# Two-layer conditioned transformer: probability-value product in split f16, row maximum subtracted partly by TensorE

## The edit

The values and the transposed probabilities are split into f16 high and low parts and multiplied in three f16 products (high x high, high x low, low x high) in place of one f32 product. ScalarE still copies the transposed probabilities to f32, and then makes the high part; GpSimd subtracts it for the low part. ScalarE evicts the values as the high part, VectorE subtracts for the low part. In units 0, 1, 2, 4, 5, 6 of layer 0's groups and 1, 3, 5, 7 of layer 1's, the row maximum is rounded to bf16 and subtracted inside PSUM by a matmul with minus the identity, and the exponential reads PSUM; in the other units VectorE subtracts as before.

```diff
-        self.vbd = sb("values", [P, TG, PAIRS * 2 * VC], F32)
+        self.vbd = sb("values", [P, TG, 2, PAIRS * 2 * VC], F16)
...
+        FOLDED = ((0, 1, 2, 4, 5, 6), (1, 3, 5, 7))[layer]
...
+            def probs_split(s, u):
...
+                pool.tensor_tensor(pt[u % 4][:, 1, :], pt32[:, u % 4, :], pt[u % 4][:, 0, :],
+                                   ALU.subtract).then_inc(s_tl, 1)
...
                 for u in range(UG):
                     if u == 4 and s.has_next2:
                         shift(s.g + 2)
+                    probs_split(s, u)
...
-            def v_copy(n, w, h):
+            def v_hi(n, w, h):
...
-                act.wait_ge(s_sub, UG * g + u + 1)
                 p = m.scores[:, u % 2, :]
+                if u in FOLDED:
+                    act.wait_ge(s_sub, shifts(g, u + 1)[0])
+                    if positive(UG * g + u - 1):
+                        act.wait_ge(s_tfull, UG * g + u - 1)
+                    ps = m.psum[:, S_BANK[u % 2], :]
+                else:
+                    act.wait_ge(s_vsub, shifts(g, u + 1)[1])
+                    ps = p
...
+            def probs_hi(s, u):
+                n = UG * s.g + u
+                act.wait_ge(s_t32, n + 1)
+                if positive(n - 3):
                     act.wait_ge(s_out, n - 3)
-                act.activation(pt32[:, u % 4, :], m.psum[:, T_BANK, :], ACT.Copy).then_inc(s_t32, 1)
+                act.activation(pt[u % 4][:, 0, :], pt32[:, u % 4, :], ACT.Copy).then_inc(s_th, 1)
...
                 if positive(UG * g + u - 1):
-                    pe.wait_ge(s_sub, UG * g + u - 1)
+                    if (u - 2) % UG in FOLDED:
+                        pe.wait_ge(s_prob, UG * g + u - 1)
+                    else:
+                        pe.wait_ge(s_vsub, shifts(g, u - 1)[1] if u else shifts(g, 0)[1] - (UG - 1 not in FOLDED))
...
+            def less_max(g, u):
+
+                pe.wait_ge(s_max, UG * g + u + 1)
+                pe.matmul(m.psum[:, S_BANK[u % 2], :].rearrange("p (a k) -> p a k", k=SEQ), m.negb[:, :],
+                          m.mxb[:, u % 2, :].unsqueeze(2).to_broadcast([P, 2 * HP, SEQ]), start=False, stop=True,
+                          skip_group_check=True).then_inc(s_sub, 1)
...
-                pe.wait_ge(s_t32, n + 1)
+                pe.wait_ge(s_tl, n + 1)
...
-                    last = pe.matmul(out, pt32[:, u % 4, p * P:(p + 1) * P],
-                                     m.vbd[:, t, pair * 2 * VC:(pair + 1) * 2 * VC], start=True, stop=True)
+                    for i, (ph, vh) in enumerate(((0, 0), (0, 1), (1, 0))):
+                        last = pe.matmul(out, pt[u % 4][:, ph, p * P:(p + 1) * P],
+                                         m.vbd[:, t, vh, pair * 2 * VC:(pair + 1) * 2 * VC],
+                                         start=(i == 0), stop=(i == 2))
...
                     probs_t(s, u)
+                    unit = ahead(s, u, 1)
+                    if unit and unit[1] in FOLDED and not (s.first and u == 0):
+                        less_max(*unit[:2])
                     unit = ahead(s, u, 2)
                     if unit:
                         scores(*unit)
...
+            def v_lo(n, w, h):
+                ps = full(w).rearrange("p (t a c) -> p t a c", t=2, a=PAIRS)
+                dve.wait_ge(s_vh, 2 * n + h + 1)
+                for ab in range(2):
+                    last = dve.tensor_tensor(value_block(h, 1, ab), ps[ab * SEQ:(ab + 1) * SEQ], value_block(h, 0, ab),
+                                             ALU.subtract)
+                last.then_inc(s_vl, 1)
...
-                    if unit:
+                    if unit and unit[1] not in FOLDED:
                         less_max(*unit[:2])
```

More of the change, by code:

```diff
@@ L111, in __init__ @@
         self.mx = sb("row_max", [P, 2, 2 * HP], F32)
+        self.mxb = sb("row_max_bf16", [P, 2, 2 * HP], BF16)
+        self.negb = sb("minus_identity_bf16", [P, P], BF16)
         self.rinv = sb("row_sum_inverse", [P, 2, 2 * HP], F32)
@@ L237, in _ @@
             pool.wait_ge(s_pool, 7)
-            pool.memset(m.vbd[:, :, :].rearrange("p t n -> p (t n)"), 0.0).then_inc(s_pool, 1)
-            v = m.vbd[:, :, :].rearrange("p t (a s c) -> p t a s c", a=PAIRS, s=2)
+            pool.memset(m.vbd[:, :, :, :].rearrange("p t h n -> p (t h n)").bitcast(F32), 0.0).then_inc(s_pool, 1)
+            v = m.vbd[:, :, 0, :].rearrange("p t (a s c) -> p t a s c", a=PAIRS, s=2)
             for ab in range(2):
@@ L362, in _ @@
             dve.tensor_copy(m.identb[:, :], m.identf[:, :])
+            dve.tensor_scalar(m.negb[:, :], m.identf[:, :], -1.0, None, ALU.mult)
             dve.tensor_tensor(m.pick[:, :], m.identf[:, 0:KD], m.identf[:, LO_ROW:LO_ROW + KD], ALU.add)
@@ L593, in attention, with value_block, split_by_act, split_by_pool @@
         t1 = m.tmp[:, :].rearrange("p (k n) -> p k n", k=KD)
-        pt32 = m.wm_h[:, :].bitcast(F32).rearrange("p (b n) -> p b n", b=4)
+        pt32 = m.wm_l[:, :].bitcast(F32).rearrange("p (b n) -> p b n", b=4)
+        pt = [m.pt[:, b] for b in range(2)] + [
+            m.wm_h[:, 4 * HP * P + b * 2 * HP * P:4 * HP * P + (b + 1) * 2 * HP * P].rearrange("p (h n) -> p h n", h=2)
+            for b in range(2)]
+        def value_block(h, part, ab):
+            v = m.vbd[ab * SEQ:(ab + 1) * SEQ, 2 * h:2 * h + 2, part, :]
+            return v.rearrange("p t (a s c) -> p t a s c", s=2, c=VC)[:, :, :, ab, 0:2 * HD]
+        ACT_HI = (0, 1, 2, 3, 4, 5, 6, 7)
+        N_HI = len(ACT_HI)
+        def split_by_act(g, u):
+            return N_HI * g + sum(v <= u for v in ACT_HI)
+        def split_by_pool(g, u):
+            return (UG - N_HI) * g + u + 1 - sum(v <= u for v in ACT_HI)
+        FOLDED = ((0, 1, 2, 4, 5, 6), (1, 3, 5, 7))[layer]
         S_BANK, T_BANK, O_BANK, W_BANK = (0, 1), 2, (4, 7), (3, 5, 6)
@@ L615, in attention @@
         s_max = sem("max_done")
-        s_sub = sem("scores_shifted")
+        s_sub = sem("scores_shifted_by_pe")
+        s_vsub = sem("scores_shifted_by_dve")
         s_prob = sem("probs_ready")
@@ L619, in attention @@
         s_t32 = sem("probs_t_copied")
-        s_v32 = sem("values_copied")
+        s_th = sem("probs_t_hi")
+        s_pth = sem("probs_t_hi_pool")
+        s_tl = sem("probs_t_lo")
+        s_vh = sem("values_hi")
+        s_vl = sem("values_lo")
         s_out = sem("heads_full")
@@ L683, in reader @@
             k = int(use[1])
-            return {"X": (s_scaled, 2 * g + k + 1), "V": (s_v32, 2 * g + k + 1), "Q": (s_ql, 2 * g + k + 1),
+            return {"X": (s_scaled, 2 * g + k + 1), "V": (s_vl, 2 * g + k + 1), "Q": (s_ql, 2 * g + k + 1),
                     "K": (s_kl, 2 * g + k + 1), "O": (s_otl, 2 * g + k + 1), "Y": (s_gate, 2 * g + k + 1),
@@ L698, in read_before, with shifts @@
             return last_reader(before + order[:n], name)
+        def shifts(g, u):
+            pe = sum(v < u for v in FOLDED)
+            return len(FOLDED) * g + pe, (UG - len(FOLDED)) * g + u - pe
         def ahead(s, u, by):
@@ L776, in modulated_lo @@
                                        ALU.subtract).then_inc(s_htl, 1)
+            def probs_split(s, u):
+                n = UG * s.g + u
+                if u in ACT_HI:
+                    pool.wait_ge(s_th, split_by_act(s.g, u))
+                else:
+                    pool.wait_ge(s_t32, n + 1)
+                if positive(n - 3):
+                    pool.wait_ge(s_out, n - 3)
+                if u not in ACT_HI:
+                    pool.tensor_copy(pt[u % 4][:, 0, :], pt32[:, u % 4, :]).then_inc(s_pth, 1)
+                    pool.wait_ge(s_pth, split_by_pool(s.g, u))
+                pool.tensor_tensor(pt[u % 4][:, 1, :], pt32[:, u % 4, :], pt[u % 4][:, 0, :],
+                                   ALU.subtract).then_inc(s_tl, 1)
             def body(s):
@@ L821, in v_copy @@
                 ps = full(w).rearrange("p (t a c) -> p t a c", t=2, a=PAIRS)
-                v = m.vbd[:, 2 * h:2 * h + 2, :].rearrange("p t (a s c) -> p t a s c", a=PAIRS, s=2)
                 for ab in range(2):
-                    r = slice(ab * SEQ, (ab + 1) * SEQ)
-                    last = act.activation(v[r, :, :, ab, 0:2 * HD], ps[r], ACT.Copy)
-                last.then_inc(s_v32, 1)
+                    last = act.activation(value_block(h, 0, ab), ps[ab * SEQ:(ab + 1) * SEQ], ACT.Copy)
+                last.then_inc(s_vh, 1)
             def exp(g, u, parity):
@@ L831, in exp @@
                     act.wait_ge(s_qs, g + 1)
-                act.wait_ge(s_sub, UG * g + u + 1)
                 p = m.scores[:, u % 2, :]
+                if u in FOLDED:
[6 more added lines that the diff above has]
+                    ps = p
                 if not masked:
-                    act.activation(p, p, ACT.Exp, scale=SM_SCALE).then_inc(s_prob, 1)
+                    act.activation(p, ps, ACT.Exp, scale=SM_SCALE).then_inc(s_prob, 1)
                     return
                 v = p.rearrange("p (a s k) -> p a s k", a=HP, s=2)
```

(41 more changed lines are left out.)

## What the kernel has to compute

```python
def _attention(x, Wqkv, Wproj, bproj):
    b, t, c = x.shape
    hd = c // H
    qkv = (x @ Wqkv).reshape(b, t, 3, H, hd).transpose(2, 0, 3, 1, 4)
    q, k, v = (qkv[0], qkv[1], qkv[2])
    scale = hd ** (-0.5)
    scores = jnp.einsum('bhqd,bhkd->bhqk', q, k) * scale
    causal = jnp.tril(jnp.ones((t, t), bool))
    scores = jnp.where(causal, scores, -jnp.inf)
    attn = jax.nn.softmax(scores, axis=-1)
    out = jnp.einsum('bhqk,bhkd->bhqd', attn, v)
    out = out.transpose(0, 2, 1, 3).reshape(b, t, c)
    return out @ Wproj + bproj
mod = jax.nn.silu(condition) @ Wada + bada
sh_a, sc_a, gt_a, sh_m, sc_m, gt_m = jnp.split(mod, 6, axis=1)
xn = _layernorm(x, g1, be1)
xm = xn * (1.0 + sc_a[:, None, :]) + sh_a[:, None, :]
x = x + gt_a[:, None, :] * _attention(xm, Wqkv, Wproj, bproj)
xn = _layernorm(x, g2, be2)
xm = xn * (1.0 + sc_m[:, None, :]) + sh_m[:, None, :]
h = jax.nn.gelu(xm @ W1 + b1, approximate=False)
x = x + gt_m[:, None, :] * (h @ W2 + b2)
```

## Baseline

| what | before |
|---|---|
| median of 3 runs | 1785.04 us (1784.35 to 1787.35) |
| the profiled execution | 1787.64 us, span 1785.5 us |
| busy PE / PEld / DVE / ACT / POOL, share of span | 92% / 61% / 81% / 46% / 22% |
| f32 probability-value matmuls (L983), instructions | 2048 |
| row maxima (L1106), one per unit: in all | 256 |
| row maxima in 200 to 500 us (layer 0 attention) | 91 |
| row maxima in 1000 to 1300 us (layer 1 attention) | 87 |
| f32 copy of transposed probabilities (L849) | 256 x 595 ns |
| exponentials of layer 0 (L840), two per unit | 256 x 503 ns |

### Profiler output for the unedited kernel

One profiled execution on the slowest core, in us unless ns is written; L12 is line 12 of the kernel. 1 busy time (PEld: TensorE's weight loads), 2 busy tenths in 40 slices (PEclk: granted clock), 3 DMA queues, 4 the chain that ended last, 5 costly groups with the idle time before them and its releaser, 6 DMA issues. The chain is left out here.

```text
span 1785.5 us, 35028 instructions
## 1 busy us (share of the span) xinstructions
PE 1646.1 (92%) x11736; PEld 1091.2 (61%) x11736; DVE 1440.4 (81%) x3318; ACT 822.1 (46%) x1451; POOL 398.5 (22%) x368
## 2 busy tenths in 40 slices
PE   4279999999988999999967999999999699999998
PEld 3157788778764544444424878778788344445444
DVE  8668999999977888888755898888888677777775
ACT  2156777777743333332214666666655333223332
POOL 5122232233103311111102133232320111111110
PEclk9689999999998999999987999999999699999999
DMA  9134334334311000000013433324333000000001
GB/s 286 42 72 102 90 71 106 90 72 103 92 40 48 1 1 0 0 0 0 0 28 80 103 72 93 91 67 106 74 85 78 24 13 24 23 23 23 23 23 36
DMA packets 89251, 102.91 MB, mean 58 GB/s; under 512 B 17698, under 2 KB 63588, under 8 KB 89188
## 3 DMA queue, kind: packets, MB, share of 16 engines
q1 hardware_dynamic: 89188, 102.09, 22.8%
HBM read 18.13 MB, written 8.40 MB: 15 GB/s over the span
## 5 line engine op out<-in xcount | busy, mean ns | idle before, releaser
L1379 ACT ACTIVATE stacked_qk<-psum,vectors 128x512 f32<-128x512 f32 x256 | 176.0, 687 | 339.3 <-PE psum L1415 337.3
L983 PE MATMUL psum<-values,mlp_w_hi 128*128 128x66 f32 x2048 | 279.0, 280 | 0.3
L1415 PE MATMUL psum<-modulated,mlp_w_hi 128*128 128x512 f16 x1024 | 264.9, 381 | 8.3 <-DVE mlp_w_lo L531 8.3
L1428 PE MATMUL psum<-stacked_qk,mlp_w_hi 128*128 128x512 f16 x1024 | 268.0, 379 | 0.0
L983 PEld LDWEIGHTS psum<-values,mlp_w_hi 128*128 128x128 f32 x2048 | 250.5, 193 | 0.5 <-issue 0.5
L1106 DVE TENSOR_REDUCE row_max<-psum 128x8 f32<-128x512 f32 x256 | 175.4, 685 | 30.6 <-PE psum L956 28.3
L849 ACT ACTIVATE mlp_w_hi<-psum 128x512 f32<-128x512 f32 x256 | 152.4, 595 | 101.0 <-PE psum L967 99.3
L1525 DVE TENSOR_TENSOR stacked_qk<-stacked_qk 128x512 f16<-128x512 f32 x256 | 177.2, 692 | 8.8
L1114 DVE TENSOR_TENSOR scores<-psum,row_max 128x512 f32<-128x512 f32 x256 | 174.8, 683 | 2.3 <-issue 0.5
L1415 PEld LDWEIGHTS psum<-modulated,mlp_w_hi 128*128 128x128 f16 x1024 | 100.5, 98 | 124.0 <-issue 11.6
L769 POOL TENSOR_TENSOR normed_or_scaled<-normed_or_scaled,modulation 128x512 f32<-128x512 f32 x56 | 57.2, 1043 | 523.8 <-DVE normed_or_scaled L1066 523.8
(11 more groups left out here) (148 smaller groups left out, 2711.4 us busy)
## 6 DMA issues: line engine op xcount, KB each, us to landing
stacked_qk<-split_qk SPq DMA_DIRECT2D x384, 128.0 KB, 2.3
stacked_qk<-split_qk SPq DMA_DIRECT2D x384, 64.0 KB, 2.0
x_tokens<-in_x SPq DMA_DIRECT2D x4, 2048.0 KB, 9.4
out_x<-x_tokens SPq DMA_DIRECT2D x16, 512.0 KB, 2.9
split_qk<-in_L_cond_ada_w SPq DMA_DIRECT2D x1, 1536.0 KB, 12.6
stacked_qk<-in_L_cond_Wada SPq DMA_DIRECT2D x2, 768.0 KB, 10.2
split_qk<-in_L_cond_fc_w SPq DMA_DIRECT2D x1, 1024.0 KB, 5.6
stacked_qk<-in_L_cond_fc_w SPq DMA_DIRECT2D x1, 1024.0 KB, 5.0
```

Source lines behind the costliest of these rows:

```text
L983: last = pe.matmul(out, pt32[:, u % 4, p * P:(p + 1) * P], m.vbd[:, t, pair * 2 * VC:(pair + 1) * 2 * VC], start=True, stop=True)
L1379: act.activation(act32[:, b % NG, :], m.psum[:, b % H_BANKS, :], func, bias=m.vcol(bias1, b), scale=1.0 / MLP_SCALE).then_inc(s_act, 1)
L1415: last = pe.matmul(m.psum[:, b % H_BANKS, :], w_1(w, k, b), m.ht[:, s.parity, h, k, :], start=(i == 0), stop=(i == len(terms) - 1))
L1428: last = pe.matmul(m.psum[:, Y_BANK[fo], :], w_2(w, j, fo), hid[:, h, j, :], start=(j == 0 and i == 0), stop=(j == JM - 1 and i == 2))
```

## Measured

The changed kernel takes 1791.55 us (median of 8 runs, 1790.56 to 1792.2), the kernel before on the same chips 1784.12 us (8 runs, 1781.16 to 1787.35). The profiled execution took 1790.56 us, with a span of 1788.8 us. The mean granted clock of TensorE is 0.962 in both profiled executions, so it has no part in this.

A forecast was written before the change was run, and what follows sets the result against it. TensorE was taken to bound the attention stages: 102 us saved on weight loads less 41 us for its subtractions gives about 61 us, of which some 45 arrive. Forecast 1742 us, range 1703 to 1784.

The forecast's parts named there:

- The forecast of TensorE's need: Attention stages: TensorE's need falls by about 61 us, to 3.03 us a unit in layer 0 and 3.18 in layer 1.
- twelve f16 weight loads: Product of probabilities and values on TensorE: 0.57 us instead of 0.97, saving 0.40 us in each of 256 units, 102 us.
- the subtraction on TensorE: Row maximum in the attention stages: at most 0.26 us of matmul in 96 and 64 units, costing 41 us.
- the start: Unit length before the change, from 91 and 87 units in 300 us: 3.30 us in layer 0, 3.45 in layer 1.
- the term for VectorE's work: Attention stages: VectorE loses 110 us of subtractions, gains 88 us of low parts: 2.77 and 3.06 us a unit.
- the overlap: Attention stages: three engines within 0.3 us, in-order queues and uneven fills let some 45 of TensorE's 61 us arrive.
- the forecast unit of 3.14 us: Layer 0 attention: a unit takes about 3.14 us after the change, 0.16 us saved in each of 128.
- the forecast of 3.26: Layer 1 attention: a unit takes about 3.26 us after the change, 0.19 us saved in each of 128.
- the way to slower that the prediction named: Both attention layers: late ScalarE and GpSimd hold up TensorE's next transpose, 0.1 us more a unit, about 1810 us; slower 0.15.

## Review

### Why the prediction was wrong

The prediction was 1742 us (1703 to 1784), a gain of some 45 us. The measured time is 1791.55 us against 1784.12, a ratio of 1.004 (1.003 to 1.005).

**The main cause** is VectorE. The low parts of the values are 128 new VectorE instructions. With these alone left out (their share of the product is then zero, while TensorE still multiplies it), the changed kernel took 1731.15 us, 0.9707 of the kernel before (0.9691 to 0.9723). TensorE was then busy 94 and 98% of a window of 200 us in each of the two attention stages, against 88 and 93% in the changed kernel. These instructions cost by their work and by a wait in front of them, for ScalarE's evictions of the values. How the 60 us divide between the two is not shown: with the same work put one slot later this wait was gone and the kernel took 1782.33 us, 9 us less, but TensorE then waited 14.1 us in 300 for the late low parts, which it had not done.

**The forecast of TensorE's need was right in layer 0 and near in layer 1.** Its busy share times the length of a unit gives 0.882 x 3.41 = 3.01 us in layer 0, where 3.03 was predicted, and 0.926 x 3.29 = 3.05 in layer 1, where 3.18 was. Two terms of it were too dear: twelve f16 weight loads took 0.43 us (0.57 forecast), and the subtraction on TensorE took 0.21 us (0.26 forecast). A third was the start: 87 units in 300 us gave 3.45 us a unit in layer 1, where the 127 steps from the first transposition of probabilities to the last give 3.40.

**The first step that failed is the term for VectorE's work.** The prediction priced 160 removed subtractions and 128 added low parts alike at 685 ns each, the mean duration of one, and so had VectorE fall by 0.17 us to 2.77 us a unit in layer 0 and stay at 3.06 in layer 1. In the timeline a removed subtraction took only 0.60 us from its start to that of the next instruction. Besides, the normalisation waits for the inverse of the row sums, and where the subtraction between them is gone it starts 0.23 us after the inverse does, where the subtraction had started 0.15 us after it in the mean. A value block of two instructions took 1.42 us. 160 x 0.60 = 96 us out at most against 64 x 1.42 = 91 us in leaves VectorE nearly where it was: busy 0.858 x 3.41 = 2.92 us a unit in layer 0 (before 0.907 x 3.30 = 2.99), and 0.923 x 3.29 = 3.04 in layer 1 (before 0.886 x 3.40 = 3.01), by the stretches from 120 to 520 and from 1000 to 1300 us. So the term was 0.15 us a unit too low in layer 0, and about right in layer 1. The whole change took 80 us of matmul time off TensorE, and 12 us off VectorE.

The Trainium skill has a rule on this in "VectorE: DVE Perf Modes", section "Two Vector instructions with no wait between them", which it calls a model: an instruction whose output begins in another group of 32 partitions than the last output into the same memory is held until all earlier ones have finished. The two halves of a value block begin at partition 0 and at partition 64; this trace agrees, with no overlap there (1.42 us for two of 0.69) and 0.08 to 0.09 us of overlap between full-height instructions. No run here changed the partitions by itself.

**The second step that failed is the overlap: the time that VectorE was thought to have to spare.** The prediction saw three engines close together and held back 16 of TensorE's 61 us for it. It weighed their work alone, though: with 2.77 us of VectorE's work in a unit of 3.14 us it left 0.37 us for all waits and gaps in layer 0. But VectorE's idle time was not room that a faster TensorE gives back. From 200 to 500 us of the kernel before, VectorE waited for TensorE only 2.8 us, 0.03 us a unit; the rest was waits for ScalarE (14.3 us in 91 units, 0.16) and small gaps, and the waits for ScalarE did not shrink with TensorE's work but grew. In the changed kernel VectorE had 2.92 us of work and 31.9 / 88 = 0.36 us of waits for ScalarE in each unit of layer 0 (31.9 us in 300 us, which is 88 units of 3.41 us). The sum, 3.28, leaves 0.13 us of a unit of 3.41, and no wait for TensorE is among it. Against the forecast unit of 3.14 us with 2.77 of work, that is 0.15 us more work and 0.12 us more of waits and gaps. Of the 31.9 us, 15.1 sit in front of the low parts of the values: each needs the eviction that ScalarE makes from the same bank. TensorE then waits for VectorE: of its 34.2 us of waits in those 300 us, 28.2 end at VectorE, at the normalised head outputs, the gated outputs and the low parts of the queries.

**Why one layer lost and one gained.** Before, TensorE needed 3.24 us a unit in layer 0 and 3.39 in layer 1, whose scores begin with a causal-mask matmul, and the pace was 3.30 and 3.40. After, VectorE with its waits sets 3.41 and 3.29. In layer 1 VectorE had had 13.8 us in 300 of waits for TensorE to give up, 0.16 us a unit, and its waits for ScalarE only rose from 14.5 to 17.2 us, against 14.3 to 31.9 in layer 0; why they rose so much more in layer 0 stays open. So layer 0 lost 13.4 us and layer 1 gained 13.5. The 3.29 us of layer 1 are near the forecast of 3.26, but as a gain they are 0.11 us and not 0.19, since the start had been counted 0.05 too high. 3.1 us more fall between the stages, and the rest of the 7.4 us between the medians is not placed by the one profile of each kernel, whose spans differ by 3.3 us.

**ScalarE and GpSimd, the way to slower that the prediction named, are not the cause.** It had them hold up the next transposition on TensorE; in the changed kernel the matmuls of TensorE's transpositions waited for the exponentials 2.6 us in 300, and their weight loads 11.8 (4.0 before). The kernel of 1731.15 us has all of ScalarE's and GpSimd's added work in it. With ScalarE's added copy left out instead (high parts alone count then) the kernel took 1787.77 us, 4 us less, and VectorE's wait for the value evictions stayed at 15.1 us. With that copy moved behind the evictions of its slot it took 1845.86 us, 54 us more, and VectorE's waits for ScalarE grew to 45.4 us. A likely reason is that the copy feeds GpSimd's low part, and GpSimd's next task feeds the projections; it was not isolated.

**The two halves of the change need each other.** The f16 split alone took 1827.05 us (ratio 1.0245), with VectorE busy 95% of a window in layer 0. The subtraction on TensorE alone took 1808.40 us (1.0125), with TensorE busy 99 to 100%. Each relieves the engine that the other loads. Together they cost 7.4 us, far less than the sum of 43.3 and 24.6, and still no gain.

### What to carry to other kernels

When the limiting engine is relieved, price the next one as carefully as the first. Do not take its idle share for spare time; look what it waits for: in layer 0 VectorE was idle 0.31 us of a unit and waited for TensorE in 0.03 of it. Price its instructions by start-to-start times of its timeline, where a removed full-height instruction may give back less than its duration and an added half-height pair may cost all of it. An engine that shows 85% busy and waits in order for a third engine can be the limit; look whether the former bottleneck now waits for it and whether it still waits for the former bottleneck. Here, the split of f32 into f16 parts moved work from TensorE to the engines that make the parts, and it paid only in the kernel in which VectorE made none of the values' low parts.

### What the runs showed of the hardware that was not expected

Two VectorE instructions of 690 ns on 64 partitions each, reading PSUM, took 1.42 us from the first's start to that of the next instruction, while a 128-partition instruction of the same duration took 0.60 us from its start to the next one's. The exponential of 128 x 256 took 478 ns from PSUM (130 instances) and 503 ns from SBUF before. GpSimd's subtraction of 128 x 512 took 1158 ns with one f32 and one f16 input and 1039 ns with two f16 inputs, which in that run were one and the same tile.
